# Decoder layer on one core: weighing the values of eight heads in one go instead of four

## The diff under test

The values are weighed in two goes for each batch: groups 0 and 1 after head 9 of the same iteration, groups 2 and 3 after head 2 of the next one. The probabilities of all 16 heads are now kept at a time: eight in `pr`, eight in the space of the third `W` buffer. The semaphore `pv_mm` counts two for each batch in place of four. In the last batch group 2 stays after head 13, and group 3 comes alone after the loop. The first load of the third `W` buffer waits for the last weighing.

```diff
--- before.py
+++ after.py
@@ -1188,7 +1188,8 @@
         negid = sb("negid", [L, L], BF16)
         mhalf = sb("mhalf2", [L, 1])
         x1b = sb("x1b", [L, D])
-        pr = sb("cpr", [P, 2 * HG, NCH * L])
+        pr = sb("cpr", [P, HH, NCH * L])
+        pr_late = W[2][:, :, :].rearrange("p q r -> p (q r)")
         oT = sb("oT", [P, NG, L])
         mx = sb("cmx", [L, 2, HH])
         mxr = sb("mxr", [L, 2, HH])
@@ -1236,6 +1237,11 @@
         mT_ev = [sem(f"mT_ev{u}") for u in range(2)]
 
         M0, M1, M2, B_O, B_S, B_T = 0, 1, 2, 3, 4, 6
+
+        def probs(h, rows=P):
+            if h < HH:
+                return pr[0:rows, h, :]
+            return pr_late[0:rows, (h - HH) * NCH * L:(h - HH + 1) * NCH * L]
 
         def stages(i):
 
@@ -1352,6 +1358,7 @@
                     if i == NB - 1:
                         X.weights(sp, Step(0, 1))
                         sp.wait_ge(X.xs_in[1], 16)
+                        sp.wait_ge(pv_mm, 2 * NB)
                         X.weights(sp, Step(0, 2))
                         for u in range(2):
                             sp.wait_ge(kq_in[u], 16 * SLOTS * NB)
@@ -1623,20 +1630,22 @@
                                        start=True, stop=True)
                     mm.then_inc(t_mm, 1)
 
-                def weigh_values(b, g):
-
-                    pe.wait_ge(exp_ok, H * b + HG * (g + 1))
-                    if g == 0:
+                def weigh_values(b, groups):
+
+                    pe.wait_ge(exp_ok, H * b + HG * (groups[-1] + 1))
+                    if groups[0] == 0:
                         wait(pe, oT_ev, b)
                         pe.wait_ge(v_ev, 2 * b + 2)
                         pe.wait_ge(c_ok, 1)
-                    for c in range(NCH):
-                        n = USED[c]
-                        for j in range(HG):
-                            h = HG * g + j
-                            mm = pe.matmul(ps[j * VC:(j + 1) * VC, B_O, g * L:(g + 1) * L], va[b % 2][0:n, c, h, :],
-                                           pr[0:n, h % (2 * HG), c * L:(c + 1) * L], start=(c == 0), stop=(c == NCH - 1))
-                    mm.then_inc(pv_mm, 1)
+                    for g in groups:
+                        for c in range(NCH):
+                            n = USED[c]
+                            for j in range(HG):
+                                h = HG * g + j
+                                mm = pe.matmul(ps[j * VC:(j + 1) * VC, B_O, g * L:(g + 1) * L], va[b % 2][0:n, c, h, :],
+                                               probs(h, n)[:, c * L:(c + 1) * L], start=(c == 0), stop=(c == NCH - 1))
+                        if g % 2:
+                            mm.then_inc(pv_mm, 1)
 
                 def turn_maximum(b, half):
                     pe.wait_ge(mxp_ok[half], b + 1)
@@ -1789,15 +1798,13 @@
                         if h == 1 and kq and t:
                             queries(i + 2)
                         if h == 2 and tail:
-                            weigh_values(i - 1, NG - 1)
+                            weigh_values(i - 1, (2, 3))
                         if h == 3 and kq and t:
                             keys(i + 2, 1)
                         if h == 4 and tail:
                             turn_weighed(i - 1)
                         if h == 4 and t:
                             turn_maximum(i, 1)
-                        if h == 5 and t:
-                            weigh_values(i, 0)
                         if h == 6 and tail:
                             turn_attended(i - 1)
                         if h == 7 and s:
@@ -1805,7 +1812,7 @@
                         if h == 8 and tail:
                             project(i - 1)
                         if h == 9 and t:
-                            weigh_values(i, 1)
+                            weigh_values(i, (0, 1))
                         if h == 10 and s:
                             values(i + 1, 1)
                         if h == 11 and s:
@@ -1831,15 +1838,15 @@
                                 mm = pe.matmul(ps[0:L, B_O, 0:D], bvr[:, k, :], wo_sb[:, k, :],
                                                start=(k == 0), stop=(k == KC - 1))
                             mm.then_inc(c_mm, 1)
-                        if h == 13 and t:
-                            weigh_values(i, 2)
+                        if h == 13 and i == NB - 1:
+                            weigh_values(i, (2,))
                         if h == 14 and tail:
                             turn_x2(i - 1)
                         if h == 15 and i == NB - 1:
                             pe.wait_ge(mT_ev[1], NB)
                             X.turn_rows(pe, Step(0, 0), M2)
                 logits(NB - 2)
-                weigh_values(NB - 1, NG - 1)
+                weigh_values(NB - 1, (3,))
                 pe.wait_ge(max_ok, H * NB)
                 X.gate_up(pe, Step(0, 0), 0, 0, 2)
                 turn_weighed(NB - 1)
@@ -1932,9 +1939,9 @@
 
                 def exps(b, h):
                     act.wait_ge(t_mm, H * b + h + 1)
-                    if h % HG == 0:
-                        wait(act, pv_mm, NG * b + h // HG - 1)
-                    act.activation(pr[:, h % (2 * HG), :], ps[:, B_T + h % 2, 0:NCH * L], ACT.Exp).then_inc(exp_ok, 1)
+                    if h % HH == 0:
+                        wait(act, pv_mm, 2 * b - 1 + h // HH)
+                    act.activation(probs(h), ps[:, B_T + h % 2, 0:NCH * L], ACT.Exp).then_inc(exp_ok, 1)
 
                 def maximum_out(b, half):
                     act.wait_ge(mT_mm[half], b + 1)
@@ -1965,7 +1972,7 @@
                 def values_out(b, c):
                     if c == 0:
                         act.wait_ge(v_mm, 2 * b + 1)
-                        wait(act, pv_mm, NG * (b - 1))
+                        wait(act, pv_mm, 2 * (b - 1))
                         act.activation(va[b % 2][:, 0:2, :, 0:DH],
                                        ps[:, M1, :].rearrange("p (c h d) -> p c h d", c=2, h=H),
                                        ACT.Copy).then_inc(v_ev, 1)
@@ -1976,7 +1983,7 @@
                                        ACT.Copy).then_inc(v_ev, 1)
 
                 def weighed_out(b):
-                    act.wait_ge(pv_mm, NG * (b + 1))
+                    act.wait_ge(pv_mm, 2 * (b + 1))
                     act.activation(oT[:, :, :], ps[:, B_O, 0:NG * L].rearrange("p (g l) -> p g l", g=NG),
                                    ACT.Copy).then_inc(oT_ev, 1)
 
```

## The program it belongs to

```python
# 16 batches, x: (16, 100, 256), ctx: (16, 361, 256), 16 heads of 16
Q, K, V = proj(x, wq, bq), proj(ctx, wk, bk), proj(ctx, wv, bv)
energy = einsum('bhqd,bhkd->bhqk', Q, K) / sqrt(16)
attn = softmax(energy)
out = einsum('bhqk,bhkd->bhqd', attn, V)      # the values, weighed
x = layernorm(x + out @ wo.T + bo)
```

## Where the time went without the edit

| | |
|---|---|
| time, median of 3 runs (lowest to highest) | 665.42 us (663.97 to 665.53) |
| the profiled execution, first to last instruction | 659.8 us |
| mean granted TensorE clock | 0.978 |
| busy: PE, DVE, ACT, POOL | 94%, 57%, 48%, 44% |
| chain of work that ended last: PE, DVE, POOL | 82%, 7%, 3% |
| L1637, the weighing of the values | 1536 instructions, 47.0 us busy on PE |
| L1699, transposes of `at`, 125 to 397 us: idle before them for DVE L2193 | 5.5 us in 14 waits of the weight load, 3.0 us in 5 of PE |
| DVE L2167, the maxima: idle before them for PE L1610, 125 to 397 us | 54.0 us in 106 waits |

### One profiled run, no edit

One profiled execution on the slowest core, in us unless ns is written; L12 is line 12 of the kernel. 1 busy time (PEld: TensorE's weight loads), 2 busy tenths in 40 slices (PEclk: granted clock), 3 DMA queues, 4 the chain that ended last, 5 costly groups with the idle time before them and its releaser, 6 DMA issues.

```text
span 659.8 us, 16890 instructions
## 1 busy us (share of the span) xinstructions
PE 623.2 (94%) x5909; PEld 531.4 (81%) x5910; DVE 375.0 (57%) x997; ACT 314.6 (48%) x813; POOL 292.8 (44%) x526
## 2 busy tenths in 40 slices
PE   7999978999999998999899979999999999999994
PEld 6999955677777776777677768899999999999994
DVE  3778786777777876788677857322222222222245
ACT  2455452777777766777667675121121222112124
POOL 4345465333463349444764252424343342425244
PEclk9999995999999999999989999999999999999998
DMA  8332204565666654444343348688676777666543
GB/s 245 109 93 75 64 28 128 161 195 179 203 191 193 191 136 127 111 127 116 104 109 103 91 143 292 227 271 224 203 212 225 234 231 218 211 196 204 180 138 140
DMA packets 73298, 109.37 MB, mean 166 GB/s; under 512 B 9802, under 2 KB 50834, under 8 KB 72466
## 3 DMA queue, kind: packets, MB, share of 16 engines
q1 hardware_dynamic: 67282, 100.40, 48.9%
q0 software_dynamic: 5952, 8.14, 5.5%
HBM read 73.77 MB, written 12.44 MB: 131 GB/s over the span
## 4 chain that ended last, share of the span: by engine, by line
PE 82%; DVE 7%; POOL 3%; issue 3%; ACT 2%; DMA 1%; SPq 0%; POOLq 0%; DVEq 0%; ACTq 0%
PE ps L804 22%; PE ps L853 11%; PE ps L1610 6%; PE ps L1662 6%; PE ps L1684 6%; PE ps L1637 5%; PE ps L1621 5%; PE ps L1542 3%; PE ps L1705 2%; PE ps L1670 2%; PE ps L1550 2%; PE ps L1531 2%; PE ps L1587 1%; POOL r_ln L365 1%; PE ps L784 1%
## 5 line engine op out<-in xcount | busy, mean ns | idle before, releaser
L2167 DVE TENSOR_REDUCE cmx<-ps 100x1 f32<-100x361 f32 x256 | 134.6, 531 | 61.1 <-PE ps L1610 56.7
L804 PE MATMUL ps<-xsT,W 128*128 128x128 f32 x1408 | 164.5, 275 | 0.0
L804 PEld LDWEIGHTS ps<-xsT,W 128*128 128x128 f32 x1408 | 160.6, 192 | 0.3 <-issue 0.2
L1937 ACT ACTIVATE cpr<-ps 128x300 f32<-128x300 f32 x256 | 104.7, 419 | 58.6 <-PE ps L1621 58.0
L1610 PE MATMUL ps<-st 96*100 96x361 bf16 x256 | 85.7, 338 | 4.7 <-DVE cmx L2167 3.4
L1621 PEld LDWEIGHTS ps<-st 120*128 120x128 bf16 x768 | 62.6, 102 | 32.6 <-issue 9.2
L853 PE MATMUL ps<-WD,hT 128*128 x384 | 88.1, 379 | 0.5 <-issue 0.5
L1621 PE MATMUL ps<-st 120*128 120x100 bf16 x768 | 76.6, 208 | 4.3 <-ACT st L1942 2.0
L853 PEld LDWEIGHTS ps<-WD,hT 128*128 128x128 f32 x384 | 70.6, 190 | 8.9 <-issue 0.5
L1008 DVE TENSOR_SCALAR y<-ps,wt 128x256 f32<-128x256 f32 x28 | 13.6, 484 | 106.3 <-PE ps L853 106.3
L719 POOL DMA_INDIRECT accd<-y,si x28 | 44.9, 1605 | 64.6 <-DMA accd<-y,si 54.5
(11 more groups left out here) (270 smaller groups left out, 1033.8 us busy)
## 6 DMA issues: line engine op xcount, KB each, us to landing
W<-in_wgu SPq DMA_DIRECT2D x32, 1408.0 KB, 6.5
st<-parts SPq DMA_DIRECT2D x192, 115.2 KB, 2.5
WD<-in_wd SPq DMA_DIRECT2D x6, 1024.0 KB, 5.5
cx<-in_ctxT SPq DMA_DIRECT2D x16, 361.0 KB, 4.1
x_sb<-in_x SPq DMA_DIRECT2D x8, 200.0 KB
x1d<-x SPq DMA_DIRECT2D x8, 200.0 KB
x1Td<-x1T SPq DMA_DIRECT2D x8, 200.0 KB, 3.5
x1T_sb<-x1Td SPq DMA_DIRECT2D x16, 100.0 KB, 3.7
```

What stands on the lines that cost most here:

```text
L804: mm = pe.matmul(out[:, i * P:(i + 1) * P], self.columns(t, k, c), self.xsT[:, t.par, k, :], start=(k == 0), stop=(k == KC - 1))
L1937: act.activation(pr[:, h % (2 * HG), :], ps[:, B_T + h % 2, 0:NCH * L], ACT.Exp).then_inc(exp_ok, 1)
L2167: dve.tensor_reduce(mx[:, half, hh:hh + 1], ps[0:L, B_S + h % 2, 0:CTX], AX_X, ALU.max).then_inc(max_ok, 1)
```

## Forecast, written ahead of the run

The matrix engine was taken to set the pace in the cross-attention: 20.5 us for 31 moved groups, less 2.4 us at head 13, 1.3 us in the first batch and 2.2 us for merging, net 14.6 us: 680.0 us, range 668 to 687.

## Timing with the edit

Change in run time: +2.2%.

| | before | after |
|---|---|---|
| time, median of 6 runs each (lowest to highest) | 665.26 us (663.10 to 666.38) | 678.83 us (677.60 to 681.67) |
| ratio, with its 95% interval | | 1.0224 (1.0194 to 1.0253) |
| span of the profiled execution | 659.8 us | 675.7 us |
| mean granted clock in it | 0.978 | 0.977 |
| a plain iteration of the cross-attention | 17.22 us | 18.27 us |

A plain iteration is one without the routing's extra work and at the full granted clock (2.4 GHz). It is measured from one batch's transposes of the weighed values to the next batch's. The changed kernel is slower by 13.6 us in the medians and by 15.9 us in the two profiled executions. Its profiled execution took 677.63 us for a span of 675.7 us.

A forecast was written before the change was run, and what follows sets the result against it.

The forecast's parts named there:

- The total: Whole kernel: 14.6 us more, giving 680.0 us, range 668 to 687 us; slower was given 0.87.
- The group at head 5 covers the wait for the attended rows: Cross-attention, head 5: the vector engine's chain sets when the transposes start; without the group the matrix engine waits about 0.66 us more.
- At head 13 up to 0.17 us per batch, 2.4 us in all, comes back: Cross-attention, head 13: x2 is done 0.17 us before its transposes, so removing the group gains at most 14 x 0.17 us.
- The two groups of the first batch, 1.3 us, come back in full: Cross-attention, first batch: with no predecessor to finish, the two groups taken out there give back 1.3 us.
- Each group costs 0.66 us at its new place, and a merged pair saves 0.07 us: Heads 9 and 2: 31 added groups cost 20.5 us at full length; merging saves at most 2.2 us.
- The late load costs nothing: The tile's late weight load waits for the last weighing, when it was issued anyhow; nothing was counted for it.
- The strongest way to the other side: Vector engine's and ScalarE's backlogs shrink with earlier scores, leaving only the merging: about 663 us; faster was given 0.07.

## Review

### Why the time rose by two per cent, as predicted, and which step of the prediction failed

The main cause: two of the four value-weighing groups of each batch stood where the matrix engine has to wait for chains of other engines anyhow, and the change moved them to places where nothing waits. There they cost 1.05 us per batch (17.22 to 18.27 us for a plain iteration), and where they had stood nothing was gained. With the new storage kept and the four groups back in their places the time was that of before (ratio 0.9996, 0.9977 to 1.0016). With only the group at head 5, or only the one at head 13, put back in its place, a plain iteration fell by 0.52 us, to 17.75 us. With one pair weighed in one go, but both waits still covered, it was below it (0.9948, 0.9927 to 0.9969).

Point by point:

- **The total.** 680.0 us was predicted, as 14.6 us on top of 665.4. Measured: 678.83 us, 13.6 us more than the 665.26 us beside it. The direction and the place were right; that the size came out so near is in part luck, as said below.
- **The group at head 5 covers the wait for the attended rows, and taking it out gives nothing back.** This held to the hundredth: from the key scores of head 5 to the transposes it is 1.41 us before and after. The reason given was only half of it. The prediction named the vector engine's chain (maximum, reciprocal, division). ScalarE's chain behind the same scores holds the projection at 3.30 us. When other matmuls were put ahead of the transposes, so that the vector engine's chain was covered, the iteration stayed at 18.26 us. When ScalarE's chain was shortened as well, the projection started 2.34 us after the scores and iterations at the full clock fell to 17.9 us, though that kernel as a whole took 697.13 us, with 16.6 us of new waits for the transfer of the keys.
- **At head 13 up to 0.17 us per batch, 2.4 us in all, comes back.** This step failed; nothing came back. The prediction looked at x2 alone, which was ready 0.17 us before it was used, and at no other chain. The transposes of x2 did follow the scores of head 13 a little sooner (1.11 us, from 1.22). But the next key scores wait for ScalarE, which works through the exponentials of head 13, the maxima (0.84 us) and the exponentials of head 14. That is 2.27 us before and after. What is gained at the transposes is waited for two heads later.
- **The two groups of the first batch, 1.3 us, come back in full, as no batch stands before it.** This step failed too. In that iteration the key scores of head 8 start 3.34 us after those of head 5 before and 3.35 us after, behind a wait for the maxima that ScalarE writes (0.60 and 0.73 us), and head 13 to the next head 0 takes 2.40 and 2.41 us. ScalarE's chain is there without any earlier batch.
- **Each group costs 0.66 us at its new place, and a merged pair saves 0.07 us.** The 0.66 us was read rightly; the saving was mis-sized. A second group in the same run added 0.52 and 0.53 us, so the saving is 0.13 us at each of 31 places, about 4 us where 2.2 had been counted. A group alone between two scores costs 0.74 us (0.88 against 0.14 without one), so a group that joins another costs 0.21 us less than one that stands alone. The Trainium skill (TensorEngine Tiling (Array Packing), Key Properties) says that "Changing tiling mode (not just tile) drains the TensorE". The trace is in line with that but does not show it: the groups use 32 columns each and their neighbours 100 or 128, and a group starts 0.23 us after the scores ahead of it where full-width work mostly follows after 0.13 to 0.14 us; but the keys behind head 0, full-width work too, also started after 0.23 us. No run varied the mode by itself.
- **The errors cancel in part, and that is luck.** Without the 2.4 us at head 13 and the 1.3 us of the first batch, and with 1.9 us more for the merging, the sum is 16.4 us (31 places at 0.53 us). The two profiles have 15.4 us more in the stage; some 1.0 us less than the sum was lost in its last three iterations. The medians differ by 13.6 us.
- **The late load costs nothing.** This held: the experts take 248.8 us from their first to their last matmul in both kernels.
- **The strongest way to the other side**, that the other engines would run ahead by as much as the groups that left and only the merging be felt, did not happen, as both chains start at scores that the matrix engine itself issues: from the scores of head 5 to the transposes it is 1.41 us and to the projection 3.30 us in both kernels. With one pair weighed where a wait was left, a plain iteration took 0.45 us less than before: 0.21 us for the merging, 0.15 us of the second group that went into that wait, and 0.10 us at head 0.

What stays open: with only the group at head 5 put back the plain iteration was as fast as with only the group at head 13 put back (17.75 us both), but the times were 674.08 and 668.47 us. The clock goes with it: the mean granted clock was 0.970 to 0.972 in all four executions of the first and 0.979 to 0.980 in those of the second, and in the one profile of each there were 17 and 7 us at 1.2 GHz in the cross-attention, which took 268.9 and 264.0 us between the first and the last transposes of the weighed values. Why the one order of the same work falls to 1.2 GHz more often was not tested.

### What to carry to other kernels

In an engine's fixed order, a piece of work costs what its place does not cover, not its own length. Before moving it, measure from the instruction that starts the dependent chain to the first one behind the gap; if another engine's chain fills that time, taking the work out gives nothing and putting it elsewhere costs in full. Look at every chain that starts there: here ScalarE's chain held the matrix engine longer than the vector engine's, which the wait was put down to. Merging small groups does pay, but only 0.21 us for each pair here, so the merged group goes where the longest wait is left.

### What the runs showed of the hardware that was not expected

- The granted clock fell from 2.4 to 1.2 GHz for stretches of mostly 3.4 or 6.8 us after quite short waits of the matrix engine: after waits of 0.52 and 0.38 us within the last two microseconds in one kernel, after one of 1.72 us in another, after one of 2.21 us in the kernel before. Not every such wait did it: the changed kernel waits 0.52 and 0.30 us at the same place of nearly every iteration, and most of these stay at the full clock. Four matmuls of 361 columns took 2.51 us in place of 1.45 then. The same iteration with and without a stretch of 3.4 us took 20.65 and 19.61 us, and another one 20.74 and 19.60 us (the kernel before against the same order with the new storage), so a stretch cost 1.0 to 1.1 us there. The Trainium skill (TensorE: Matmul & The Clock Gate, Part 1: The HAM clock gate) has the two levels; the trace agrees, the granted clock in these stretches being 0.50.
- Writing the exponentials into the space of a weight buffer took 423 ns for each against 418 ns in their own tile, as the profile after has it (and 419 ns before), and a change of storage of this size was not seen in the time.
